# One block for a top-2 mixture of eight experts: first layers beside normalisation and routing, kept in a ring

**Profiler page.** One profiled execution on the slowest core, in us unless ns is written; L12 is line 12 of the kernel. 1 busy time (PEld: TensorE's weight loads), 2 busy tenths in 40 slices (PEclk: granted clock), 3 DMA queues, 4 the chain that ended last, 5 costly groups with the idle time before them and its releaser, 6 DMA issues. The chain is left out here.

```text
span 2329.1 us, 49606 instructions
## 1 busy us (share of the span) xinstructions
PE 2023.1 (87%) x18068; PEld 1531.8 (66%) x18068; DVE 1574.3 (68%) x3198; ACT 1254.5 (54%) x2840; POOL 796.4 (34%) x698
## 2 busy tenths in 40 slices
PE   6669999999996989789999967784998899999964
PEld 3359989899984666556666645664674566666654
DVE  5689999999997988645445356545465665656644
ACT  3279888888861767523332226741343566656631
POOL 1124444444461333234444443311000333333333
PEclk7579999999997999989999978985898899999975
DMA  2100000000002000055345300001000000000001
GB/s 58 42 1 8 14 9 14 15 8 15 13 3 76 9 9 5 16 111 112 73 96 124 74 18 11 1 1 52 1 0 11 1 4 5 5 5 5 1 2 37
DMA packets 41414, 61.75 MB, mean 27 GB/s; under 512 B 9464, under 2 KB 18208, under 8 KB 40800
## 3 DMA queue, kind: packets, MB, share of 16 engines
q1 hardware_dynamic: 41184, 58.66, 10.4%
HBM read 56.02 MB, written 2.62 MB: 25 GB/s over the span
## 5 line engine op out<-in xcount | busy, mean ns | idle before, releaser
L827 POOL TENSOR_TENSOR a_probs<-a_probs,a_rsums 128x1024 f32<-128x1024 f32 x64 | 121.3, 1896 | 322.6 <-DVE a_rsums L875 322.6
L1504 POOL TENSOR_TENSOR f_h<-f_gated,f_w_spread 128x512 f32<-128x512 f32 x128 | 161.6, 1268 | 196.8 <-DVE f_gated L1558 93.8
L1558 DVE TENSOR_TENSOR f_gated<-f_silu,f_up 128x512 f32<-128x512 f32 x128 | 87.2, 686 | 184.4 <-PE f_up L1635 169.8
L2330 ACT ACTIVATE f_combine<-f_logits,f_neg_row_max 128x128 f32<-128x128 f32 x512 | 198.4, 395 | 0.5 <-DVE f_neg_row_max L2188 0.5
L1598 ACT ACTIVATE f_silu<-f_gate 128x512 f32<-128x512 f32 x128 | 76.2, 597 | 222.7 <-PE f_gate L1635 220.3
L2149 POOL TENSOR_TENSOR f_slot_sum<-f_slot_sum,f_logits 128x512 f32<-128x512 f32 x96 | 122.6, 1277 | 182.7 <-DVE f_slot_max L2267 94.8
L1650 PEld LDWEIGHTS f_acc<-f_down,f_h 128*128 128x128 f32 x1024 | 129.5, 192 | 42.0 <-issue 37.2
L2157 POOL TENSOR_TENSOR f_acc<-f_acc,f_row_factor 128x512 f32<-128x512 f32 x128 | 136.3, 1066 | 60.6 <-DVE f_slot_max L2267 38.5
L2391 PE MATMUL f_give_bank<-f_y,f_combineT 128*128 128x128 f32 x1024 | 140.1, 280 | 12.1 <-DVE f_y L2237 7.5
L863 DVE TENSOR_REDUCE a_negmax<-a_score_bank 128x8 f32<-128x1024 f32 x64 | 78.2, 1223 | 103.4 <-PE a_score_bank L1004 103.4
L2380 PE MATMUL f_slot_bank<-f_logits,f_xn 128*128 128x128 f32 x1024 | 137.4, 277 | 6.4 <-issue 5.4
(11 more groups left out here) (325 smaller groups left out, 5044.7 us busy)
## 6 DMA issues: line engine op xcount, KB each, us to landing
f_w_spread<-f_routing_rows SPq DMA_DIRECT2D x64, 512.0 KB, 10.1
f_w<-in_f_w SPq DMA_DIRECT2D x16, 256.0 KB, 2.5
a_cT<-in_ctxT SPq DMA_DIRECT2D x16, 192.0 KB, 2.5
f_gate_up<-in_f_guT SPq DMA_DIRECT2D x1, 2048.0 KB, 7.9
out<-x_resident SPq DMA_DIRECT2D x8, 256.0 KB, 2.4
c_cT<-in_ctxT SPq DMA_DIRECT2D x8, 192.0 KB, 2.4
a_ctx<-in_ctx SPq DMA_DIRECT2D x8, 192.0 KB, 2.5
f_phi<-in_f_phi SPq DMA_DIRECT2D x1, 1024.0 KB, 5.3
```

What stands on the lines that cost most here:

```text
L827: nc.gpsimd.tensor_tensor(probs[:, u], probs[:, u], rsums[:, u, :].unsqueeze(2).to_broadcast([S, 8, S]), ALU.mult).then_inc(normalised, 1)
L1504: nc.gpsimd.tensor_tensor(h[:, u % KEPT, :], gated[:, u % 2, :], w_spread[:, u // PER, u % PER, :], ALU.mult).then_inc(weighted, 1)
L2330: last = nc.scalar.activation(back[:, m % BACKS, j, :], raw[:, m % RING, j, :], ACT.Exp, bias=neg_row[:, k, b:b + 1], accum_out=row_part[: ...
```

**Old kernel.**

| what | us |
|---|---|
| time, median of 3 runs (lowest, highest) | 2326.81 (2326.65, 2334.06) |
| the profiled execution: its time, its span | 2330.86, 2329.1 |
| this layer in the span: first statistics to last addition | 1575.9 to 1767.5 |
| its weight loads: TensorE's first turn | 1582.0 |
| normalisation and router: to the last logits copy | 1612.7 |
| routing chain: to the gated weights | 1625.3 |
| bias stage: to the last bias addition | 1649.3 |
| two-layer loop, with a 1.28 us table load of ScalarE for Silu ahead of its first activation | 1649.7 to 1767.5 |
| whole kernel: TensorE, VectorE, ScalarE busy | 2023.1, 1574.3, 1254.5 |

**Reference program.**

```python
def _L2_ffn_ref(tokens, gate_w, w1, b1, w2, b2):   # B, S, H = 32, 128, 128; E = 8
    cap = int(1.25 * N / E)
    x = tokens.reshape(N, H)
    probs = jax.nn.softmax(x @ gate_w.T, axis=-1)
    top2_w, top2_idx = jax.lax.top_k(probs, 2)
    counts = jnp.bincount(a_e, length=E)
    keep = counts <= cap
    ...
    h = jax.nn.silu(jnp.einsum('ech,efh->ecf', buf, w1) + b1[:, None, :])
    y = jnp.einsum('ecf,egf->ecg', h, w2) + b2[:, None, :]
    contrib = y[a_e, p] * (a_w * valid.astype(x.dtype))[:, None]
    return contrib.reshape(N, 2, H).sum(axis=1).reshape(B, S, H)

x = x + jnp.tanh(g_ffn[2]) * _L2_ffn_ref(_layernorm(x, axis=-1), ...)
```

**Patch.** The two blocks become one. The turned x of a group goes straight into the array that all later products read, and is copied once instead of twice. TensorE multiplies three first layers behind each normalised group but the first, 13 more behind the last group's router product and two more behind the counts, 36 in all; their activations are kept in a ring of 40 in SBUF. The remaining 28 go one behind every second second-layer product. Logits stay in one PSUM bank. The turn of the weights and the bias product are made for one group at a time, in the loop, and the bias is added to x ahead of that group's eight weighted additions. Hidden and mixed products have three banks each instead of two. Router weights, first-layer and second-layer weights have a semaphore each. The statistics are made two groups ahead of the normalisation, and no hardware loop is left in this layer. Lines taken away are left out below where they stand in the kernel shown above.

```diff
@@ -1223,82 +1223,99 @@
     nc, E, TOP = core.nc, 8, 2
     CAPACITY = int(1.25 * B * S / E)
     PAD = 8 - TOP
+    UNITS, RING = GROUPS * E, 40
+    PER_GROUP = 3
+    BEFORE_COUNTS = PER_GROUP * (GROUPS - 1) + 13
+    LEAD = BEFORE_COUNTS + 2
     with ExitStack() as ctx:
         sb = lambda name, shape: core.sbuf("f2_" + name, shape, ctx=ctx)
         sem = lambda name: core.sem(ctx, "f2_" + name)
...
+        turn_bank, logit_bank = core.psum(ctx, "f2_turn_bank", [128, 512]), core.psum(ctx, "f2_logit_bank", [128, 512])
+        hidden_banks = [core.psum(ctx, f"f2_hidden_bank{k}", [128, 512]) for k in range(3)]
+        mix_banks = [core.psum(ctx, f"f2_mix_bank{k}", [128, 512]) for k in range(3)]
+        norm = Norm(core, ctx, "f2", turn_bank)
         gw, w1, b1_s, w2, b2_s = (sb("gw", [D, E]), sb("w1", [D, E, D]), sb("b1", [D, E]), sb("w2", [D, E, D]),
                                   sb("b2", [E, D]))
...
+        xT = sb("xT_all", [D, B * S])
         negmax, shifted, exps, sums, rsums = (sb("negmax", [S, B]), sb("shifted", [S, B, E]), sb("exps", [S, B, E]),
                                               sb("sums", [S, B]), sb("rsums", [S, B]))
         cand, top8, marked = sb("cand", [S, B, PAD + E]), sb("top8", [S, B, 8]), sb("marked", [S, B, PAD + E])
         chosen, counts, keep = sb("chosen", [S, B, E]), sb("counts", [S, E]), sb("keep", [S, E])
         w, wk, wg = sb("w", [S, B, E]), sb("w_kept", [S, B, E]), sb("w_gated", [S, B, E])
...
         wT = sb("wT", [E, B * S])
...
+        h = sb("h", [D, RING, N])
+        router_landed, first_landed, second_landed = sem("router_landed"), sem("first_landed"), sem("second_landed")
+        xT_kept, scored, chain, exp_done, ready = (sem(n) for n in ("xT_kept", "scored", "weighting", "exp_done",
+                                                                     "ready_for_exp"))
+        counts_in, counted, wg_done = sem("counts_in"), sem("counted"), sem("wg_done")
         wT_turned, wT_kept, biased, bias_added = (sem(n) for n in ("wT_turned", "wT_kept", "biased", "bias_added"))
         hidden, activated, mixed, added = (sem(n) for n in ("hidden", "activated", "mixed", "added"))
...
+        at = lambda g: (g // 2, g % 2, g)
+        group_x = lambda g: core.X_groups[:, g // 2, g % 2]
+        tokens = lambda g: slice(g * N, (g + 1) * N)
+        logits = logit_bank[:, 0:B * E].rearrange("p (b e) -> p b e", e=E)
         with nc.Block() as block:
             @block.sync
             def _(sp):
...
+                load(sp, router_landed, [(gw[:, :], gate_wT)])
+                load(sp, first_landed, [(b1_s[:, :], b1), (w1[:, :, :], w1T)])
+                load(sp, second_landed, [(b2_s[:, :], b2), (w2[:, :, :], w2T)])
                 load_ahead(sp, ahead)
 
             @block.gpsimd
             def _(pool):
...
+                for g in range(GROUPS):
+                    norm.gpsimd_rstd(pool, *at(g))
 
             @block.scalar
             def _(act):
...
+                def activate(n):
+                    if n >= RING:
+                        act.wait_ge(mixed, n - RING + 1)
+                    act.wait_ge(hidden, n + 1)
+                    nc.scalar.activation(h[:, n % RING, :], hidden_banks[n % 3][:, :], ACT.Silu,
+                                         bias=b1_s[:, n % E:n % E + 1]).then_inc(activated, 1)
+
+                def keep_weights(g):
+                    act.wait_ge(wT_turned, g + 1)
+                    nc.scalar.activation(wT[:, tokens(g)], turn_bank[0:E, :], ACT.Copy).then_inc(wT_kept, 1)
+
                 for g in range(GROUPS):
...
+                    act.wait_ge(norm.turned, g + 1)
+                    nc.scalar.activation(xT[:, tokens(g)], turn_bank[:, :], ACT.Copy).then_inc(xT_kept, 1)
+                    if g == 0:
+                        act.wait_ge(first_landed, 32)
+                    else:
+                        for n in range(PER_GROUP * (g - 1), PER_GROUP * g):
+                            activate(n)
+                for n in range(PER_GROUP * (GROUPS - 1), LEAD):
+                    if n == PER_GROUP * (GROUPS - 1) + 2:
+                        act.wait_ge(ready, 1)
+                        nc.scalar.activation(exps[:, :, :], shifted[:, :, :], ACT.Exp).then_inc(exp_done, 1)
+                    activate(n)
+                keep_weights(0)
+                for m in range(UNITS):
+                    if m % E == E - 4 and m // E + 1 < GROUPS:
+                        keep_weights(m // E + 1)
+                    if m % 2 == 0 and LEAD + m // 2 < UNITS:
+                        activate(LEAD + m // 2)
 
             @block.vector
             def _(dve):
...
+                norm.vector_stats(dve, *at(0))
+                norm.vector_stats(dve, *at(1))
+                for g in range(GROUPS):
+                    if g >= 2:
+                        dve.wait_ge(norm.turned, g - 1)
+                    norm.vector_normalise(dve, *at(g))
+                    if g + 2 < GROUPS:
+                        norm.vector_stats(dve, *at(g + 2))
                 wide = lambda a: a.unsqueeze(2).to_broadcast([S, B, E])
...
                 nc.vector.memset(cand[:, :, :], BIG).then_inc(chain, 1)
+                dve.wait_ge(scored, GROUPS)
+                nc.vector.tensor_reduce(negmax[:, :], logits, AX.X, ALU.max, negate=True).then_inc(chain, 1)
+                dve.wait_ge(chain, 2)
+                nc.vector.tensor_tensor(shifted[:, :, :], logits, wide(negmax[:, :]), ALU.add).then_inc(ready, 1)
                 dve.wait_ge(exp_done, 1)
                 nc.vector.tensor_reduce(sums[:, :], exps[:, :, :], AX.X, ALU.add).then_inc(chain, 1)
                 dve.wait_ge(chain, 3)
@@ -1318,118 +1335,107 @@
                                         ALU.add).then_inc(counts_in, 1)
                 nc.vector.tensor_tensor(w[:, :, :], chosen[:, :, :], cand[:, :, PAD:], ALU.mult).then_inc(chain, 1)
                 dve.wait_ge(counted, 1)
...
+                nc.vector.tensor_scalar(keep[:, :], logit_bank[:, 0:E], float(CAPACITY), None, ALU.is_le).then_inc(chain, 1)
                 dve.wait_ge(chain, 8 + 2 * B)
                 nc.vector.tensor_tensor(wk[:, :, :], w[:, :, :], keep[:, :].unsqueeze(1).to_broadcast([S, B, E]),
                                         ALU.mult).then_inc(chain, 1)
                 dve.wait_ge(chain, 9 + 2 * B)
                 nc.vector.tensor_scalar(wg[:, :, :], wk[:, :, :], core.gates[:, 6:7], None, ALU.mult).then_inc(wg_done, 1)
...
+                dve.wait_ge(wg_done, 1)
+
+                def add_bias(g):
                     dve.wait_ge(biased, g + 1)
...
+                    nc.vector.tensor_tensor(group_x(g), logit_bank[:, :].rearrange("p (j d) -> p j d", j=G), group_x(g),
                                             ALU.add).then_inc(bias_added, 1)
+
+                for m in range(UNITS):
+                    g, e = m // E, m % E
+                    if e == 0:
+                        add_bias(g)
+                        dve.wait_ge(bias_added, g + 1)
+                    else:
+                        dve.wait_ge(added, m)
+                    dve.wait_ge(mixed, m + 1)
+                    for j in range(G):
+                        x = group_x(g)[:, j, :]
+                        last = nc.vector.scalar_tensor_tensor(
+                            out=x, in0=mix_banks[m % 3][:, j * S:(j + 1) * S], scalar=wg[:, g * G + j, e:e + 1],
+                            in1=x, op0=ALU.mult, op1=ALU.add)
+                    last.then_inc(added, 1)
 
             @block.tensor
             def _(pe):
...
+                def expand(n):
+                    pe.wait_ge(xT_kept, n // E + 1)
+                    if n >= 3:
+                        pe.wait_ge(activated, n - 2)
+                    nc.tensor.matmul(hidden_banks[n % 3][:, :], w1[:, n % E, :], xT[:, tokens(n // E)], start=True,
+                                     stop=True).then_inc(hidden, 1)
+
+                def route(g):
+                    pe.wait_ge(xT_kept, g + 1)
                     for j in range(G):
                         b = g * G + j
...
+                        last = nc.tensor.matmul(logit_bank[:, b * E:(b + 1) * E], xT[:, b * S:(b + 1) * S], gw[:, :],
+                                                start=True, stop=True)
+                    last.then_inc(scored, 1)
+
+                def turn_weights(g):
+                    if g:
+                        pe.wait_ge(wT_kept, g)
+                    for j in range(G):
+                        last = nc.tensor.transpose(turn_bank[0:E, j * S:(j + 1) * S], wg[:, g * G + j, :], core.ident[:, :])
+                    last.then_inc(wT_turned, 1)
+
+                def weigh_bias(g):
+                    pe.wait_ge(wT_kept, g + 1)
+                    if g:
+                        pe.wait_ge(bias_added, g)
+                    for j in range(G):
+                        b = g * G + j
```

(121 more changed lines are left out.)

**Estimate beforehand.** TensorE bounds the loop: from the first second layer near 1632.5 us, seven groups at 11.7 us and a VectorE-bound last at 10.2 make 92, ending near 1725 instead of 1767.5, 42 us saved: 2285 us, range 2275 to 2298.

**Effect.** The edit saved 1.7% of the run time.

The kernel takes 2291.68 us (median of four runs, 2288.62 to 2296.02) against 2330.43 us before (now four runs, 2326.65 to 2335.53, one more than in the table above): a ratio of 0.9827, 95% interval 0.9806 to 0.9847. The profiled execution took 2296.02 us, its span is 2294.2 us.

What follows compares the result with a forecast made beforehand.

Steps and rivals of the forecast that it cites:

- its loop: Two-layer loop from the first second layer: seven groups at 11.7 us and a last at 10.2 us, 92 us.
- The clock rises beside normalisation: TensorE beside normalisation: clock rises from 0.50 in the second group, a first layer then costs 0.86 instead of 1.7 us.
- The routing chain: After the logits: two more table loads, 1.28 us each, and a wait; gated weights near 1630 instead of 1625.3 us.
- The head start: Start of the loop: first second layer near 1632.5 us instead of 1654.
- The last group: End of the loop: without first layers, bounded by VectorE, 8 x 1.18 + 0.8 = 10.2 us.
- the limit named for the first seven groups: Loop's first seven groups: TensorE sets the pace, 11.7 us each, against VectorE's 10.2 us.
- The reason given for the bias stage: Bias stage ahead of the loop: TensorE at clock 0.50; stage and head start give about half of 42 us saved.
- The first layers beside normalisation: Groups before routing: TensorE needs 3.9 us each with first layers, as the 4.0 us of now.
- The rival: Whole kernel: clock stays at 0.50 among mixed work, TensorE work doubles, about 2400 us; slower given 0.04.

**Why the prediction was right, and where its loop was too short.**

The forecast was 2285 us, in a range of 2275 to 2298, on 42 us saved; the kernel took 2291.68 us and saved 38.75 us. The layer itself went from 192.6 to 155.7 us, 36.8 us less. The other 1.9 us between the medians lie outside the layer, where the code is the same, and are luck: of the layer's own saving the forecast had 5 us too much, since its loop was too short.

**The main cause.** TensorE's low-clock and idle time ahead of the loop was shortened and filled: a stage of 24 us of weight turns and bias products at clock 0.50 is gone into the loop, 36 of 64 first layers have left the loop for the time beside normalisation and chain, and normalisation itself got shorter. Undone one at a time, putting the bias stage back ahead of the loop lengthens the layer by 8.5 us, and leaving only two first layers ahead of the loop lengthens it by 14.0 us. What is left with two ahead is still 22.8 us shorter than before: 11.2 us of it in normalisation, where one copy of the turned x, no copy of logits and earlier statistics bring the logits from 36.9 to 25.8 us, and 11.7 us behind the gated weights (143.2 to 131.5 us), where the bias stage is gone. That stage in the kernel before (stretch, length, busy us of TensorE, its weight loads, VectorE, ScalarE and GpSimd, then the clock, 0.50 with TensorE busy throughout):

```profile
1626.00:1640.00 14.00, 14.00 (x59) 10.03 (x58) 2.77 (x4) 3.52 (x6) 0.00 (x0) 0.50 0.00 1
```

Of the new normalisation order no run took one part alone from the kernel with two first layers ahead. With the statistics group by group again in the kernel after, VectorE and GpSimd need 3.82 to 3.90 us per group, against 4.0 us before and 2.45 us with the statistics early and nothing beside; by that estimate nearly all of the 11.2 us is the statistics' and little the copies'.

**The clock rises beside normalisation.** It was forecast to rise in the second group, and did: 0.51 from 1588 to 1592 us, 1.00 from 1592 to 1616 us with TensorE busy throughout. A group takes 3.9 us, as forecast, and the last logits stand 38.3 us into the layer where 38.6 us was forecast. In the Trainium skill, the page TensorE: Matmul & The Clock Gate, section What's actually happening, says that the low rate is the resting state and that activity releases it. The rise agrees with that.

**The routing chain.** Its two table loads and the wait behind two activations were forecast to put the gated weights at 54.1 us into the layer; they stand at 53.4 us. The load takes 1.28 us and Exp starts 1.31 us after the activation ahead of it (1619.49 to 1620.80 us). What the sum left out is that both loads with Exp between them keep ScalarE from the first layers for 3.04 us, and that TensorE, its three banks full, stands still for 2.02 us of it; it cost nothing on the path, as the chain was still the longer one. In the Trainium skill, ScalarE: Activation LUTs, section What ACT_TABLE_LOAD costs, puts a load at about 1.28 us, which the trace shows, and a drain of about 1.38 us on top, which this trace does not show: 1.31 us is all that lies between the two activations.

**The head start.** The first second layer was forecast 21.5 us nearer to the layer's start than before, and came 21.6 us nearer.

**The loop was the mis-sized term.** It was put at 92 us and takes 98.2 us (first second layer at 1635.26 us, last addition ended at 1733.51 us). Six of its seven first groups take 12.3 us, not 11.7: a second layer takes TensorE 0.89 to 1.00 us, where 0.86 us was used (the old loop's 1.75 us per unit less a first layer's 0.86 us would have given 0.89 us), and a bias product 1.08 us against 0.9 us. Over the six groups that is 3.6 us. The first group takes 13.95 us, 2.2 us more than forecast: 0.6 us as in the other groups, and 1.6 us because the clock falls to 0.50 from 1636.3 to 1639.7 us, behind the turn of the gated weights, a wait of 0.81 us and the first bias product. The last group takes 10.5 us against 10.2. TensorE never waited from 1640 to 1722 us, so the limit named for the first seven groups was the right one, and so was VectorE for the last: 32 additions in 9.26 us without a gap.

**The reason given for the bias stage was incomplete.** The forecast took the stage out and charged 1.4 us per group to the loop, at full clock; it did not say why the stage stood at 0.50. With the kernel before raised to full clock ahead of that stage by discarded first layers, the clock fell within 6 us of the stage's start although TensorE had been busy without a break for the last 4 us, and the kernel took 2331.7 us, no less than before (ratio 0.9997, 0.9983 to 1.0012). With one dense product of 512 columns put between the groups' thin ones, the clock stayed at 1.00 through the stage, and eight bias records took 1.15 us instead of 2.07. So the place in the loop pays mostly by the clock. With the stage put back in front of the loop, its work costs some 20 us there and takes some 12 us out of the loop. At full clock the stage took 20.8 us with eight products of 0.86 us added, 13.9 us by estimate without them, and that is near the 12 us. In the Trainium skill, the page TensorE: Matmul & The Clock Gate, section What's actually happening, says that the rate is set by how busy the array has been of late. By the busy time of the profile the run with discarded first layers does not bear it out: TensorE was busy from 1636 to 1645 us without a break and its clock stood at 0.50; here the measurement decides.

**The first layers beside normalisation paid a third of their price.** The forecast compared 3.9 us per group with the old 4.0 us and saw the 21 first layers there as nearly free. Against the old order that holds: with the statistics group by group, VectorE and GpSimd alone take 3.9 us per group, and the layer takes 157.5 us, 1.8 us more than after. But the comparison that counts is the new order without them: 12.5 us sooner to the logits. Of the 18 us (21 x 0.86) they take from the loop, the layer keeps 6.5 us. The 13 beside the chain, 11 us of work, bring 7.5 us, since they lengthen the chain by 4.5 us. The rival, that the clock would stay at 0.50 among mixed work and the kernel take about 2400 us, did not come: but for 3.4 us at the loop's start the clock was full from 1592 us to the end of the layer.

**What to carry to other kernels.**

Ask of a TensorE stage of thin products not only how long it is but at which granted clock it runs: spread between dense products it cost 12 us here, gathered in one stage 20 to 24 us. Before filling an idle engine in a stage, work out how long the stage would be without the filling; moved work is worth only what that stage does not lengthen. Lay a sum for a full engine from start-to-start times of the instruction kinds in the old loop, each for itself; 0.03 to 0.14 us on each of 56 second layers was half of the miss here.

**What the runs showed of the hardware.**

- TensorE's clock fell from 1.00 to 0.50 in a stretch of nothing but weight turns (128 rows to 8) and bias products over 8 rows. It fell in both bias stages that began at full clock without dense products in them: at about 1635 us with discarded first layers ahead, TensorE busy without a break from 1631 us on, and at about 1642 us with the stage put back in the new kernel, there with short waits in between (1.66 of 2.00 us busy). It also fell for 3.4 us at the loop's start in the kernel after, behind a wait of 0.81 us. With one 512-column product per group it stayed at 1.00 for the whole 20.8 us stage. Whether the turns or the bias products let it fall was not tried.
- A switch of ScalarE's table showed as a load of 1.28 us and nothing beside it: 1.31 us from the end of the last Silu to the start of Exp, and as much from Exp to the next Silu.
- The start of this layer in the profiled spans varied by 8.7 us (1574.4 to 1583.1) with the same code ahead of it, as much as some effects of this study; the layer's own length is the steadier measure.
